# Cross-attention and 64 experts on one core: weight pieces ahead of the tile output, the routing weight in the hidden product, and the bias as one full matmul

## The diff under test

Output pass: the high and the low part of the bias, one row each before, become rows 0 and 32 of a zeroed tile of 128 rows, and two matmuls of one row each become one matmul of 128 rows. Expert pass: both engines split all eight gate and up pieces ahead of the output of tile t-1 and of the split of the transposed hidden tile (three pieces came ahead of it before); TensorE waits for each pair of chunks by itself, not for a whole matrix; the routing weight multiplies silu times up and no longer the output, for which a third record tile is loaded; the output waits for the add before it, and the add for its record. ScalarE's first two experts are written out ahead of the loop.

```diff
         bo_row = s.sb("bo_row", [1, H])
-        bo_hi, bo_lo = s.sb("bo_hi", [1, H], F32R), s.sb("bo_lo", [1, H], F32R)
+        bo_rows = s.sb("bo_rows", [P, H], F32R)
+        HI_ROW, LO_ROW = slice(0, 1), slice(32, 33)
...
-        ones_row = s.sb("ones_row", [1, P], F32R)
+        ones_rows = s.sb("ones_rows", [P, P], F32R)
...
             def _(pool):
+                nc.gpsimd.memset(f32(bo_rows[:]), 0.0).then_inc(bo_zeroed, 1)
                 nc.gpsimd.memset(ident[:], 0.0).then_inc(set_up, 1)
                 nc.gpsimd.memset(before[:], 1.0).then_inc(set_up, 1)
                 nc.gpsimd.memset(ones[:], 1.0).then_inc(masks_ready, 1)
-                nc.gpsimd.memset(f32(ones_row[:]), 1.0).then_inc(masks_ready, 1)
+                nc.gpsimd.memset(f32(ones_rows[:]), 1.0).then_inc(masks_ready, 1)
...
@@ -903,8 +905,7 @@
                     if first:
                         pe.wait_ge(bo_ready, 2)
                         pe.wait_ge(masks_ready, 7)
-                    nc.tensor.matmul(o[:, b, cols], ones_row[:], bo_hi[:, cols], start=False, stop=False)
-                    nc.tensor.matmul(o[:, b, cols], ones_row[:], bo_lo[:, cols], start=False, stop=True).then_inc(gemm_done, 1)
+                    nc.tensor.matmul(o[:, b, cols], ones_rows[:], bo_rows[:, cols], start=False, stop=True).then_inc(gemm_done, 1)
...
@@ -951,7 +952,8 @@
                 act.wait_ge(cn_done, 1)
                 nc.scalar.copy(c_hi[:, 0], cn[:, 0]).then_inc(c_hi_done, 1)
                 act.wait_ge(small_in, 32)
-                nc.scalar.copy(bo_hi[:], bo_row[:]).then_inc(bo_ready, 1)
+                act.wait_ge(bo_zeroed, 1)
+                nc.scalar.copy(bo_rows[HI_ROW], bo_row[:]).then_inc(bo_ready, 1)
...
                 dve.wait_ge(bo_ready, 1)
-                nc.vector.tensor_tensor(bo_lo[:], bo_row[:], f32(bo_hi[:]), ALU.subtract).then_inc(bo_ready, 1)
+                nc.vector.tensor_tensor(bo_rows[LO_ROW], bo_row[:], f32(bo_rows[HI_ROW]), ALU.subtract).then_inc(bo_ready, 1)
...
@@ -1207,7 +1209,6 @@
                 yield raw_d[:, c], raw_in[2], d_hi[:, b, c], d_lo[:, b, c]
         GU = C
         PIECES = GU + CI
-        EARLY = 3
...
@@ -1233,6 +1234,7 @@
             @block.sync
             def _(sp):
                 sp.dma_start(rec_g[:], table[REGION:REGION + P, :]).then_inc(rec_g_in, 16)
+                sp.dma_start(rec_w[:], table[REGION:REGION + P, :]).then_inc(rec_w_in, 16)
...
@@ -1252,6 +1254,9 @@
                         sp.wait_ge(added, 16 * t)
                     sp.sem_inc(sp_passed, 1)
                     record(rec_s, t - 1, rec_s_in)
+                    sp.wait_ge(hidden_done, t + 2)
+                    sp.sem_inc(sp_passed, 1)
+                    record(rec_w, t + 1, rec_w_in)
                     sp.wait_ge(gathered, 16 * (t + 3))
                     sp.sem_inc(sp_passed, 1)
                     record(rec_g, t + 3, rec_g_in)
...
                 record(rec_s, last_tile, rec_s_in)
+                sp.wait_ge(rec_w_in, 16 * last_tile + 32)
+                sp.sem_inc(sp_passed, 1)
...
                 def add(t):
 
+                    pool.wait_ge(rec_s_in, 16 * (t + 2))
+                    pool.sem_inc(pool_passed, 1)
                     pool.wait_ge(y_done, t + 3)
                     pool.sem_inc(pool_passed, 1)
                     nc.gpsimd.indirect_dma_start(
@@ -1326,9 +1335,9 @@
                     pe.wait_ge(xT_lo_done, t + 1)
                     pe.wait_ge(hidden_done, t + 1)
                     for k, o in enumerate((gate_ps, up_ps)):
-                        if e is not None:
-                            pe.wait_ge(w_lo_done, PIECES * e + (k + 1) * (C // 2))
                         for c in range(C):
+                            if e is not None and c % 2 == 0:
+                                pe.wait_ge(w_lo_done, PIECES * e + k * (C // 2) + c // 2 + 1)
                             nc.tensor.matmul(o[:, 0:I], xT_hi[:, c], gu_hi[:, b, k, c], start=(c == 0), stop=False)
                             nc.tensor.matmul(o[:, 0:I], xT_hi[:, c], gu_lo[:, b, k, c], start=False, stop=False)
                             last = nc.tensor.matmul(o[:, 0:I], xT_lo[:, c], gu_hi[:, b, k, c], start=False, stop=(c == C - 1))
...
-                def output(t):
+                def output(t, is_first=False):
                     act.wait_ge(down_done, t + 2)
-                    act.wait_ge(rec_s_in, 16 * (t + 2))
-                    nc.scalar.activation(y[:], y_ps[:], ACT.Copy, scale=rec_s[:, 1:2]).then_inc(y_done, 1)
+                    if not is_first:
+                        act.wait_ge(added, 16 * (t + 1))
+                    nc.scalar.copy(y[:], y_ps[:]).then_inc(y_done, 1)
...
-                def tile(t, e=None, b=None, more=False):
+                def tile(t, e=None, b=None, more=False, is_first=False):
 
                     act.wait_ge(gu_done, 2 * t + 1)
                     act.wait_ge(hidden_done, t + 1)
                     nc.scalar.activation(silu[:], gate_ps[:, 0:I], ACT.Silu).then_inc(silu_done, 1)
                     tokens_high(t + 1)
                     if e is not None:
-                        split(e, b, 0, EARLY)
-                    output(t - 1)
+                        split(e, b, 0, GU)
+                    output(t - 1, is_first)
                     act.wait_ge(hT_done, t + 2)
                     nc.scalar.copy(hT_hi[:], hT_ps).then_inc(hT_hi_done, 1)
-                    if e is not None:
-                        split(e, b, EARLY, GU)
                     if more:
                         load_gate_up(e + 1)
...
                 def expert(e, b, has_next, has_second):
                     if has_next:
-                        expert_tiles(act, e, lambda t: tile(t, e + 1, 1 - b, has_second), tile)
+                        expert_tiles(act, e, lambda t: tile(t, e + 1, 1 - b, has_second, isinstance(e, int) and e == 0), tile)
                         split(e + 1, 1 - b, GU, PIECES)
                         if has_second:
                             load_down(e + 2)
                     else:
                         expert_tiles(act, e, tile, tile)
-                experts(act, expert)
+                experts(act, expert, peel=True)
...
@@ -1433,14 +1441,14 @@
                     dve.wait_ge(silu_done, t + 1)
                     dve.wait_ge(gu_done, 2 * t + 2)
                     dve.wait_ge(hT_done, t + 1)
-                    nc.vector.tensor_tensor(hidden[:], silu[:], up_ps[:, 0:I], ALU.mult).then_inc(hidden_done, 1)
+                    dve.wait_ge(rec_w_in, 16 * (t + 1))
+                    nc.vector.scalar_tensor_tensor(out=hidden[:], in0=silu[:], scalar=rec_w[:, 1:2], in1=up_ps[:, 0:I],
+                                                   op0=ALU.mult, op1=ALU.mult).then_inc(hidden_done, 1)
                     tokens_low(t + 1)
                     if e is not None:
-                        split(e, b, 0, EARLY)
+                        split(e, b, 0, GU)
                     dve.wait_ge(hT_hi_done, t + 1)
                     nc.vector.tensor_tensor(hT_lo[:], hT_ps, f32(hT_hi[:]), ALU.subtract).then_inc(hT_lo_done, 1)
-                    if e is not None:
-                        split(e, b, EARLY, GU)
 
                 dve.sem_inc(hidden_done, 1)
                 dve.sem_inc(hT_lo_done, 1)
```

More of the change, by code:

```diff
@@ L750, in output_pass @@
         consts_in, small_in, set_up, filled = s.sem("consts_in"), s.sem("small_in"), s.sem("set_up"), s.sem("filled")
-        masks_ready, rs_ready, bo_ready, fill_ready = s.sem("masks_ready"), s.sem("rs_ready"), s.sem("bo_ready"), s.sem("fill_ready")
+        bo_zeroed, masks_ready, rs_ready, bo_ready, fill_ready = s.sem("bo_zeroed"), s.sem("masks_ready"), s.sem("rs_ready"), s.sem("bo_ready"), s.sem("fill_ready")
         cn_done, c_hi_done, c_lo_done, gemm_done, d_done = s.sem("cn_done"), s.sem("c_hi_done"), s.sem("c_lo_done"), s.sem("gemm_done"), s.sem("d_done")
@@ L1184, in experts_pass @@
         y = s.sb("y", [P, H])
-        ident, rec_g, rec_s = s.sb("ident", [P, P]), s.sb("rec_g", [P, 2]), s.sb("rec_s", [P, 2])
+        ident, rec_g, rec_w, rec_s = s.sb("ident", [P, P]), s.sb("rec_g", [P, 2]), s.sb("rec_w", [P, 2]), s.sb("rec_s", [P, 2])
         gate_ps, up_ps, hT_ps = s.ps("gate", [P, HALF]), s.ps("up", [P, HALF]), s.ps("hT", [P, HALF // P, P])[:, 0:CI]
@@ L1192, in experts_pass @@
         w_hi_done, w_lo_done = s.sem("w_hi_done"), s.sem("w_lo_done")
-        rec_g_in, rec_s_in, gathered, added = s.sem("rec_g_in"), s.sem("rec_s_in"), s.sem("gathered"), s.sem("added")
+        rec_g_in, rec_w_in, rec_s_in, gathered, added = s.sem("rec_g_in"), s.sem("rec_w_in"), s.sem("rec_s_in"), s.sem("gathered"), s.sem("added")
         xT_done, xT_hi_done, xT_lo_done = s.sem("xT_done"), s.sem("xT_hi_done"), s.sem("xT_lo_done")
```

## The program it belongs to

```python
x = x + xattn(layernorm(x), ctx, mask, Wq, bq, Wk, bk, Wv, bv, Wo, bo, gamma, beta, residual_scale)
x = x + ffn(layernorm(x), gate_weight, w_gate, w_up, w_down)

# the end of xattn: 4 x 1024 tokens of 1024 features
delta = residual_scale * (ctx @ Wo.T + bo)
delta = (delta - mean) / sqrt(var + 1e-5) * gamma + beta

# ffn: 64 experts, 8 of them for each token, inner size I = 384
scores = softmax(x @ gate_weight.T)
topk_w, topk_idx = top_k(scores, 8)
topk_w = topk_w / sum(topk_w)
# tokens sorted by expert
g, u = ragged_dot(tokens, w_gate), ragged_dot(tokens, w_up)
out  = ragged_dot(silu(g) * u, w_down)
y = sum(outs * topk_w)
```

## Where the time went without the edit

| what | before |
|---|---|
| median of 3 runs | 6835.75 us |
| profiled execution, its own time | 6831.15 us |
| its span in the profile | 6829.2 us |
| mean granted TensorE clock (1 = 2.4 GHz) | 0.991 |
| TensorE busy | 6695.8 us (98%) |
| VectorE busy | 3294.1 us (48%) |
| ScalarE busy | 3004.1 us (44%) |
| GpSimd busy | 1120.7 us (16%) |
| bias matmuls, L906 and L907, busy | 31.7 and 25.1 us, 64 of each |
| memory traffic over the span | 153 GB/s |

### One profiled run, no edit

How to read it: one execution, slowest core, us unless ns; L and a number is a source line. 1 busy time by engine, 2 the same in 40 slices (tenths; PEclk the granted TensorE clock), 3 DMA queues, 4 the chain that set the end, 5 groups by cost and what they waited for, 6 DMA issues and landing times.

```text
span 6829.2 us, 104167 instructions
## 1 busy us (share of the span) xinstructions
PE 6695.8 (98%) x34594; PEld 5941.0 (87%) x34595; DVE 3294.1 (48%) x4252; ACT 3004.1 (44%) x3636; POOL 1120.7 (16%) x1013
## 2 busy tenths in 40 slices
PE   9999999999999999799999999999999999999998
PEld 7888887887888777699999999999999999999998
DVE  4443325999999798632443333322422323333333
ACT  3222225888888545333444344422422333333333
POOL 1000000000000255411111111111111111111111
PEclk9999999999999999899999999999999999999999
DMA  8863555555555666465776667654644556556665
GB/s 259 228 197 144 156 138 145 130 129 126 128 128 133 181 165 169 136 154 121 189 200 166 157 163 185 162 123 105 184 105 105 136 128 164 147 139 159 159 148 149
DMA packets 692631, 1047.87 MB, mean 153 GB/s; under 512 B 259953, under 2 KB 490097, under 8 KB 692530
## 3 DMA queue, kind: packets, MB, share of 16 engines
q0 software_dynamic: 109792, 368.12, 24.8%
q1 hardware_dynamic: 426352, 381.24, 21.7%
q10 hardware_dynamic: 156386, 297.29, 12.6%
HBM read 724.14 MB, written 322.31 MB: 153 GB/s over the span
## 4 chain that ended last, share of the span: by engine, by line
PE 53%; DMA 2%; issue 1%; ACT 1%; DVE 1%; ACTq 0%; SPq 0%; POOLq 0%; DVEq 0%
PE moe_ps_gate L1332 5%; PE moe_ps_gate L1333 5%; PE moe_ps_gate L1334 5%; PE moe_ps_up L1334 5%; PE moe_ps_y L1321 5%; PE moe_ps_up L1332 5%; PE moe_ps_up L1333 5%; PE moe_ps_y L1319 5%; PE moe_ps_y L1320 5%; PE moe_ps_xT L1309 3%; DMA out<-moe_y,moe_rec_s 1%; PE moe_ps_hT L1340 1%; DMA moe_rec_s<-table 1%; ACT moe_y L1371 0%; DVE moe_gu_lo L1426 0%
## 5 line engine op out<-in xcount | busy, mean ns | idle before, releaser
L1332 PE MATMUL moe_ps_gate<-moe_gu_hi,moe_xT_hi 128*128 128x384 f32 x2288 | 793.3, 347 | 25.4 <-DVE moe_gu_lo L1426 20.9
L1436 DVE TENSOR_TENSOR moe_hidden<-moe_silu,moe_ps_up 128x384 f32<-128x384 f32 x286 | 158.5, 554 | 1305.1 <-PE moe_ps_up L1334 1016.6
L1333 PE MATMUL moe_ps_gate<-moe_gu_lo,moe_xT_hi 128*128 128x384 f32 x2288 | 768.9, 336 | 0.0
L1334 PE MATMUL moe_ps_gate<-moe_gu_hi,moe_xT_lo 128*128 128x384 f32 x2288 | 768.5, 336 | 0.0
L1334 PE MATMUL moe_ps_up<-moe_gu_hi,moe_xT_lo 128*128 128x384 f32 x2288 | 765.1, 334 | 0.0
L1332 PE MATMUL moe_ps_up<-moe_gu_hi,moe_xT_hi 128*128 128x384 f32 x2288 | 764.2, 334 | 0.0
L1333 PE MATMUL moe_ps_up<-moe_gu_lo,moe_xT_hi 128*128 128x384 f32 x2288 | 764.2, 334 | 0.0
L1371 ACT ACTIVATE moe_y<-moe_ps_y,moe_rec_s 128x1024 f32<-128x1024 f32 x287 | 320.7, 1117 | 906.5 <-PE moe_ps_y L1321 494.7
L1319 PE MATMUL moe_ps_y<-moe_d_hi,moe_hT_hi 128*128 128x512 f32 x1722 | 700.4, 407 | 1.9 <-DVE moe_hT_lo L1441 1.9
L1289 POOL DMA_INDIRECT out<-moe_y,moe_rec_s x287 | 458.6, 1598 | 1443.1 <-ACT moe_y L1371 1370.1
L1321 PE MATMUL moe_ps_y<-moe_d_hi,moe_hT_lo 128*128 128x512 f32 x1722 | 677.3, 393 | 0.0
(11 more groups left out here) (202 smaller groups left out, 14172.5 us busy)
## 6 DMA issues: line engine op xcount, KB each, us to landing
first_raw<-in_w_gate ACTq DMA_DIRECT2D x63, 1536.0 KB, 7.0
first_raw<-in_w_up ACTq DMA_DIRECT2D x63, 1536.0 KB
moe_raw_d<-in_w_down ACTq DMA_DIRECT2D x63, 1536.0 KB
proj_a_raw<-in_ctxT POOLq DMA_DIRECT2D x64, 512.0 KB, 5.0
kst<-proj_o SPq DMA_DIRECT2D x256, 128.0 KB, 2.8
vst<-proj_o SPq DMA_DIRECT2D x64, 512.0 KB, 2.6
qst<-proj_o SPq DMA_DIRECT2D x256, 128.0 KB, 2.2
att_kt<-kst SPq DMA_DIRECT2D x64, 512.0 KB, 3.6
```

The costliest lines, as they stand in the source:

```text
L1332: nc.tensor.matmul(o[:, 0:I], xT_hi[:, c], gu_hi[:, b, k, c], start=(c == 0), stop=False)
L1333: nc.tensor.matmul(o[:, 0:I], xT_hi[:, c], gu_lo[:, b, k, c], start=False, stop=False)
L1334: last = nc.tensor.matmul(o[:, 0:I], xT_lo[:, c], gu_hi[:, b, k, c], start=False, stop=(c == C - 1))
```

## Measured

Change in run time: -0.41%.

| what | before | after |
|---|---|---|
| median of 5 runs | 6833.43 us | 6804.19 us |
| profiled execution, its own time | 6831.15 us | 6805.54 us |
| its span | 6829.2 us | 6803.8 us |
| granted TensorE clock | 0.991 | 0.992 |
| output pass, first to last product of c_hi and wo_hi | 2302.7 to 2800.0: 497.3 us | 2303.2 to 2784.4: 481.2 us |

The kernel became 29.2 us faster. The ratio is 0.9959, with a 95% interval of 0.9948 to 0.9970. In the two traces the spans differ by 25.4 us: 16.1 us fall in the output pass and 9.1 us in the expert pass.

What follows compares the result with a forecast made beforehand. TensorE was taken to bound both stages, with VectorE setting the output stage's pace once its wait is gone. 6835.75 - 18 (output stage) - 16 (experts) = 6801.75, about 6802 us; range 6786 to 6821 us.

Steps and rivals of the forecast that it cites:

- The bias takes 0.46 us less per half of a tile: Output pass, last product to the transposes behind the bias: 0.98 us falls to about 0.52 us with one full-row bias matmul.
- VectorE doesn't let all of it through; 0.6 us per tile, 18 us in all: Output pass: of 0.92 us saved per tile, only VectorE's 0.60 us idle comes through, for some 30 tiles, 18 us.
- Most of the 20.9 us that TensorE waits for the gate's low parts goes, worth 16 us: Expert pass: eight pieces ahead of the output and waits pair by pair remove most of six 20.9 us waits, counted 16 us.
- The margin of 0.8 us ahead of the output product is positive: Expert pass: the transposed hidden tile's low part would end near 4006.03, the output product starts at 4006.82, 0.8 us left.
- The strongest way to a slower kernel: Negative margin: output product waits 1.5 us in 62 first tiles, 93 us added, about 6895 us; slower by over 0.2%: 0.06.
- The third record load costs nothing: Expert pass: SyncE's extra record load lies beside TensorE's work, so no time was counted for it.

## Afterwards

### Why the prediction was right, and where its two sizes were off

The forecast was 6802 us, 34 us less; measured were 6804.19 us, 29.2 us less. 2.3 us of the closeness are luck: the forecast started from 6835.75 us, the median of three runs, and the median of five is 6833.43 us.

The main cause of the gain is that both halves of the change gain, about as much as each other: with the new output pass alone the kernel was 12.5 us faster, with the new expert pass alone 13.9 us. In the output pass one bias matmul takes the place of two, and VectorE, which had waited 0.60 us in a tile for that product, lets 0.41 us of it through. In the expert pass TensorE waits less at six experts that have a single tile, and runs less of the time at 1.2 GHz.

- **The bias takes 0.46 us less per half of a tile.** Right in kind and near in size: from the last product to the next work TensorE took 0.98 us with two matmuls of one row, and 0.47 us with one of 128 rows, 0.51 us less.
- **VectorE doesn't let all of it through; 0.6 us per tile, 18 us in all.** The mechanism is right and shown. With the bias matmul left out altogether, tiles stayed 15.24 and 15.35 us apart, and TensorE's waits in 250 us of the pass grew from 8.7 to 16.7 us. The size was off: the distance fell from 15.71 to 15.30 us, by 0.41 us. VectorE's 0.60 us of waiting for the product had hidden 0.33 us of issue in every second tile, 0.17 us per tile, that no product can shorten. 0.41 us for 30 tiles would be 12 us. That the pass still gained 16.1 us in the traces is in part luck: 5.2 us came in its first six tiles and its last one, which the forecast didn't count by themselves. Timed alone the new output pass gave 12.5 us. In its trace the output pass gained 15.0 us, and the unchanged expert pass was 5.4 us longer, 3.3 us of them by TensorE's clock.
- **Most of the 20.9 us that TensorE waits for the gate's low parts goes, worth 16 us.** This is the step that failed in part. The waits did go, to 1.7 us. But the forecast took a removed wait for removed time. The waits stood behind six experts of a single tile, where ScalarE and VectorE have a full set of weight pieces to split inside one tile. There their round is longer than TensorE's 13.66 us: the six rounds of ScalarE, from silu to silu, took 18.2 to 22.6 us before and 17.5 to 19.5 us after. So TensorE came sooner to the gate and then waited 9.8 us for the hidden tile (0.5 us before) and 4.9 us for the low part of the tokens (2.0 us before), and all its waits fell from 25 to 20 us only. The expert pass gained 9.1 us in the traces and 13.9 us timed alone.
- **TensorE's clock has no term in the forecast, and some 6 us of the expert pass's gain are the clock's.** In the expert pass TensorE was granted 1.2 GHz for 23.9 us before and for 6.8 us after, and 2.4 GHz in the rest. Instructions that wait for nothing but start late add up to 9.1 us before and 3.3 us after. That the sum of the forecast came close is luck to that extent.
- **The margin of 0.8 us ahead of the output product is positive.** Right for nearly all tiles. The output product waited 2.3 us in all for the low part of the transposed hidden tile. 1.8 us of it stood at the very last tile, where it had waited 1.9 us before; the other two waits, 0.2 and 0.3 us, stood behind single-tile experts. The strongest way to a slower kernel, 1.5 us at each of 62 first tiles, didn't come about.
- **The third record load costs nothing.** Right for the changed kernel: VectorE waited for it six times, 22.3 us in all, but at none of the tiles at which TensorE waited for the hidden tile. And those waits went from 9.8 to 2.2 us by moving the load of the down weights behind the silu, with the record load in place. The 2.2 us that were left then did stand behind waits for that record.

What of the new expert pass does it? Two things can be told apart.

- **The order of the pieces, mostly by the clock.** With three pieces ahead of the output again the expert pass took 3950.6 us, 4.6 us more, and the gain was 20.7 us instead of 29.2 us. TensorE's waits were no longer than in the changed kernel (19.0 against 19.7 us). But it was at 1.2 GHz for 27.3 us of the pass, and late starts without a wait came to 9.0 us instead of 3.3 us. Why the order does this to the clock isn't shown, but it holds over all the runs. In the four kernels with eight pieces ahead and 287 tiles (the change, the new expert pass alone, one wait for a whole matrix, the down weights' load moved) the traces have TensorE at 1.2 GHz for 6.8 to 10.2 us of the expert pass, which takes 3944.5 to 3946.0 us, and the clock over the whole execution, on average over the runs of each, is 0.9920 to 0.9922. In the three with three pieces ahead (before, the new output pass alone, three pieces put back) it is 23.9 to 27.3 us, 3950.6 to 3960.5 us, and 0.9905 to 0.9911.
- **The rest, by the waits.** Three pieces ahead with all the rest of the change is 4.5 us shorter in the expert pass than the kernel before, 3950.6 against 3955.1 us. The late starts without a wait are the same there (9.0 and 9.1 us), those with one fell from 26.3 to 21.3 us. Two traces of one and the same old expert pass took 3955.1 and 3960.5 us, so a difference of 4.5 us between two traces is not much by itself; the late starts with a wait were 26.3 and 27.5 us in those two.

Of this rest the waits by pairs give nothing that can be measured. With one wait for a whole matrix in their place the gain was 26.5 us and the pass took 3944.9 us, with TensorE waiting 11.6 us at the gate and 0.4 us for the hidden tile: the wait moved and the end did not. Moving the down weights' load took most of the wait for the hidden tile away, and the waits for the transposed hidden tile's low part grew from 2.3 to 7.5 us, at a gain of 27.2 us. How the rest divides between the output that no longer waits for its record and ScalarE's fewer table loads was not tried.

### What to carry to other kernels

A wait of the busiest engine is an upper bound of what its removal brings, as long as the clock stays as it is. Before counting it, take the round of the engines that feed it at the same spot: where that round is longer than the busy engine's own (here 17.5 to 22.6 us against 13.66 us, at six of 64 experts), the wait comes back under another name. Read the granted clock around such waits too, before and after: here two orders of the same work had nearly the same waits and differed by 4.6 us, with 20 us more or less at 1.2 GHz. And an engine that waits a little for the one that sets the pace may be hiding overheads of its own; subtract these before taking the wait for its slack.

### What the runs showed of the hardware

A matmul with one row of weights cost more time than one with 128 rows. The two of one row started 0.32 us behind the product and 0.34 us behind each other, and the work behind them 0.32 us later, where matmuls of 128 rows and the same 512 columns stand 0.23 to 0.24 us apart. The weight load of the first began only after 0.35 us that the trace puts down to issue, while those of 128 rows run beside the matmul ahead. The page "TensorEngine Tiling (Array Packing)" of the Trainium skill, under "Tiling Modes", says that a change of the tiling mode drains TensorE. If one row counts as another mode than 128, that would agree with the 0.09 us extra going in and coming out. It doesn't explain the 0.11 us extra between the two matmuls of one row, which have the same shape, and no run here tells the drain from another cause.

TensorE's clock fell in or just behind long waits, and not at every one. Before, TensorE waited 3.05 to 5.6 us in one piece at each of six single-tile experts, and at five of them the clock fell to 1.2 GHz. With three pieces put back it waited 2.3 to 2.9 us at five of them, with a second wait of 0.3 to 1.3 us close behind, and the clock fell at each. In the changed kernel it waited 0.9 to 2.4 us, with 0.7 to 1.7 us close behind, and the clock fell at two of the six: at one it had waited 1.5 and 0.7 us, while a pair of 2.4 and 0.7 us passed without a fall. So the sum of the waits alone doesn't tell where it falls, and no run here varied one wait by itself.

The silu's table was loaded 31 times in the expert pass before, once in each of the 31 rounds of ScalarE's loop over two experts, and a single time after the change. The groups of ScalarE before:

```profile
L1389 ACT ACT_TABLE_LOAD x31 | 39.8, 1283 | 123.1 <-issue 87.0 <-PE moe_ps_up L1334 36.2
```

and after:

```profile
L1399 ACT ACT_TABLE_LOAD x1 | 1.3, 1283 | 4.4 <-issue 4.4
```

With the new output pass alone there were 31 as well, with the new expert pass alone one. The page "ScalarE activation tables: per-element evaluation and per-set limits" of the Trainium skill, under "Table sets in the compiler and the runtime", says that the loads are placed block by block. The loss of 30 loads agrees with that, as the change writes ScalarE's first two experts out ahead of the loop; but it also replaced the scaled copy, and no run parts the two. 38.5 us of ScalarE's time went with them (30 times 1.283 us). Most of these loads stood where TensorE waited for nothing; three of them stood at the end of single-tile rounds, as at 4862.08. These three rounds became 4.6, 2.8 and 2.8 us shorter, of the other three two became 0.4 and 1.3 us shorter and one 1.4 us longer. So the loads may be a part of what the expert pass gained.
